# A three-stage transformer layer on 8 cores: where the third stage's weight conversions stand in the GpSimd DMA queue

### Which function is being tuned?

```python
x = x + 0.5 * ffn(layernorm(x))     # "layer 1", p1
x = x + attention(layernorm(x))     # 16 heads, window of 64
x = x + 0.5 * ffn(layernorm(x))     # "layer 3", p3, the same weights as p1

def ffn(xt):                        # D = H = 1024, E = 15 experts, top 3
    shared = relu(xt @ sW1 + sb1) @ sW2 + sb2
    probs  = softmax(xt @ router_W + router_b)
    top_p, top_i = top_k(probs, 3)  # cw: top_p at the three experts, else 0
    h  = relu(einsum('nd,edh->neh', xt, eW1) + eb1)
    ye = einsum('neh,ehd->ned', h, eW2) + eb2
    return shared + einsum('ned,ne->nd', ye, cw)
```

### Which lines change?

The conversions of expert 10 are issued as soon as the last z stores have landed, ahead of all gathers. Those of experts 4 and 8 are issued after the gathers of expert 0 (main and rest), ahead of the main gathers of expert 1; before, all six came behind these. The wait on the z stores and the sizes of all transfers stay as they are; for layer 1 the order is what it was.

```diff
-CONV_1, CONV_A, CONV_3, DIRECT = (12,), (0, 1, 2, 3, 5, 6, 7, 9, 13), (4, 8, 10), (11, 14)
+CONV_1, CONV_A, CONV_3, DIRECT = (12,), (0, 1, 2, 3, 5, 6, 7, 9, 13), (10,), (11, 14)
+CONV_M = (4, 8)
...
                 if not load_x:
                     for j in range(nch - nz, nch):
                         g.wait_ge(*zst[j % nz].at((ps, j)))
-                if load_x:
-                    for e in converted:
-                        for m in range(2):
-                            convert(g, e, m, 0, DC)
+                for e in converted:
+                    for m in range(2):
+                        convert(g, e, m, 0, DC)
...
                 else:
                     gather(main[0], four)
                     gather(rest[0], [0])
-                    gather(main[1], four)
-                    for e in converted:
+                    for e in CONV_M:
                         for m in range(2):
                             convert(g, e, m, 0, DC)
+                    gather(main[1], four)
                     g.wait_ge(*outs.at("base"))
```

### What did one profiled run look like?

The page is one execution under the profiler, slowest core; times in us unless marked ns, Lnnn a source line. Parts: engine busy times, 40 slices in busy tenths (PEclk is TensorE's granted clock), DMA queues, the critical chain, the costliest instruction groups (busy, mean ns, idle before and its releaser), DMA issues. The chain is left out here.

```text
span 2082.7 us, 29993 instructions; the slowest of 8 cores (2015.7 to 2082.7 us)
## 1 busy us (share of the span) xinstructions
PE 1652.0 (79%) x10031; PEld 827.6 (40%) x10206; DVE 644.6 (31%) x1282; ACT 746.7 (36%) x1555; POOL 600.9 (29%) x574
## 2 busy tenths in 40 slices
PE   1778999999999816888889977798502899987986
PEld 0434444444444303444455534333201444443443
DVE  4272121222221253445543343743100222211212
ACT  2512233233233112566776764122200333432332
POOL 3003222232232052444533340001200453433432
PEclk9987899999999957999999989999755999998998
DMA  9998999999999984599897899227999988859774
GB/s 246 222 114 142 206 199 223 199 191 232 221 199 216 201 204 126 121 147 138 140 115 95 104 185 142 49 88 217 197 109 119 222 201 208 219 111 199 180 139 70
DMA packets 127292, 346.48 MB, mean 166 GB/s; under 512 B 20234, under 2 KB 20490, under 8 KB 122772
## 3 DMA queue, kind: packets, MB, share of 16 engines
q0 software_dynamic: 101568, 215.68, 66.3%
q1 hardware_dynamic: 23364, 119.93, 18.1%
q10 hardware_dynamic: 2192, 8.65, 1.3%
HBM read 415.30 MB, written 146.53 MB: 270 GB/s over the span
## 5 line engine op out<-in xcount | busy, mean ns | idle before, releaser
L576 PE MATMUL bk<-m,m 128*128 128x512 bf16 (+1 forms) x2012 | 444.6, 379 | 30.1 <-ACT m L730 9.3
L594 PE MATMUL bk<-m,m 128*128 128x512 bf16 x1794 | 433.0, 391 | 13.1 <-DVE m L1063 9.2
L1153 POOL DMA_INDIRECT m<-zd,m x135 | 142.6, 1056 | 654.7 <-issue 280.0
L576 PEld LDWEIGHTS bk<-m,m 128*128 128x128 bf16 x2048 | 196.2, 100 | 267.1 <-issue 74.2
L1066 DVE TENSOR_SCALAR m<-bk,m 128x512 f32<-128x512 f32 x150 | 109.1, 749 | 527.0 <-PE bk L594 527.0
L594 PEld LDWEIGHTS bk<-m,m 128*128 128x128 bf16 x1856 | 181.3, 100 | 218.2 <-issue 52.1
L730 ACT ACTIVATE m<-bk,m 128x512 bf16<-128x512 f32 (+1 forms) x256 | 169.3, 667 | 252.4 <-PE bk L576 250.2
L704 PE MATMUL bk<-m,m 128*128 128x128 bf16 x1080 | 87.0, 228 | 144.6 <-DMA m<-zd,m 142.5
L802 ACT COPY m<-bk 128x1024 bf16<-128x1024 bf16 x135 | 136.2, 1010 | 151.0 <-PE bk L704 151.0
L349 POOL DMA_DIRECT2D m<-eW x136 | 99.2, 743 | 288.6 <-PE bk L576 167.6
L1161 POOL DMA_INDIRECT out<-m,m x75 | 119.4, 1592 | 154.8 <-DMA out<-m,m 60.5
(11 more groups left out here) (162 smaller groups left out, 1609.2 us busy)
## 6 DMA issues: line engine op xcount, KB each, us to landing
m<-eW POOLq DMA_DIRECT2D x136, 512.0 KB, 16.3
m<-wb SPq DMA_DIRECT2D x32, 2048.0 KB, 17.5
wb<-eW POOLq DMA_DIRECT2D x72, 512.0 KB, 11.2
Yd<-m SPq DMA_DIRECT2D x60, 512.0 KB, 8.4
wb<-eW POOLq DMA_DIRECT2D x8, 2048.0 KB, 99.9
m<-x ACTq DMA_DIRECT2D x4, 2048.0 KB, 22.8
zd<-m SPq DMA_DIRECT2D x32, 256.0 KB, 18.4
out<-m SPq DMA_DIRECT2D x16, 512.0 KB, 2.7
```

Of the source, the lines that this page charges most:

```text
L576: mm = pe.matmul(bank[2 + n % 2][:, 0:w], wt[:, c, dh * P:(dh + 1) * P], XT[:, c, 0:w] if subs[i][2] == 4 else XT5[:, c, :], start=(c == 0 ...
L594: mm = pe.matmul(ybank[q % 3], H[:, c, b * P:b * P + P], wt[:, c, 512 * n:512 * n + 512], start=(c == 0), stop=(c == DC - 1))
L1153: g.indirect_dma_start(xrow[h], None, zd, bass.IndirectOffsetOnAxis(ap=idx[:, b0 + b:b0 + b + 1], axis=0), bounds_check=last_row, oob_is_e ...
```

### How fast was the old version?

| what | value |
|---|---|
| median of 3 runs | 2073.12 us (2069.41 to 2079.04) |
| profiled execution | 2084.22 us; span of the slowest core (core 0) 2082.7 us |
| spans of the 8 cores | 2015.7 to 2082.7 us |
| TensorE busy | 1652.0 us (79%) |
| DMA busy, slices 25 to 27 of 40 (52.07 us each, counted from 0, the first begins at 1301.7 us) | 0.2, 0.2, 0.7 |
| longest wait of TensorE for gathered rows (L704) in layer 3, core 0 | 107.6 us |
| the same on core 3 and core 4 | 97.7 us, 95.4 us |
| TensorE's granted clock, core 0, 1520 to 1600 us | 0.50 |
| DMA share, core 0, 1645 to 1840 us | 0.82 |
| TensorE busy, core 0, 1645 to 1840 us | 177.60 of 195 us |

### Faster or slower?

Faster: a run takes 3.4% less time than it did.

The kernel after the change took 2001.44 us (median of four runs), against 2071.26 us before (median of four, 2065.15 to 2079.04); the ratio is 0.966 with a 95% interval of 0.9585 to 0.9735. The forecast was 1994 us, with a range of 1972 to 2022. One of the four runs after, 2107.39 us, had the cores of one die at a lower granted clock, and such runs, or such cores of a run, are compared with nothing in this document. The three others took 1993.65, 1993.85 and 2009.03 us.

What follows compares the result with a forecast made beforehand. The prediction took GpSimd's in-order DMA queue as the bound where the change acts. The old 107.6 us wait, less about 25 and some 3, gave 80 us (about 70 with quicker cores), taken as 79: 1994 us, range 1972 to 2022.

Steps and rivals of the forecast that it cites:

- A conversion costs 19 us of all 16 engines: In GpSimd's DMA queue, from 1490 to 1600 us: a 2 MiB conversion takes about 19 us, six about 115 us.
- Expert 10's conversions are nearly free at the end of the z stores: Their 38 us run from about 1312 to 1350, with engines 0.2 busy, before the first gathers at 1369.69.
- A new wait of 10 to 35 us, taken as 25, before expert 0's second product: Expert 1's gathers, behind four conversions, land by 1465 to 1490; TensorE asks at 1456.12, so it waits some 10 to 35 us.
- The sum: Core 0: 107.6 less about 25 less some 3 is 80 us gained; about 70 with the quicker cores; 79 taken.
- No conversion is left ahead of the late gather, so the old wait goes: TensorE's 107.63 us wait until 1600.32 goes, as no conversion is left ahead of the rest's gather.
- Some 3 us are given back for weights loaded less far ahead: On core 0, some 3 us come off the gain for weights that were loaded far ahead during the gap.
- The rival that would have made it slower: Slowed conversions hold up expert 1's gathers and out's stores by over 110 us: about 2085 us; chance of slower 0.02.

### Why the forecast of 1994 us held, and which of its terms were off

**The main cause.** In the kernel before, the first gather of expert 2 stood in GpSimd's DMA queue behind six weight conversions, and TensorE stood still for 95 to 108 us on every core (101.8 in the mean), because the gather landed only behind them. The change starts the six conversions earlier, two of them in a stretch in which the DMA engines had nothing to do. The wait for rows fell to 44.3 us, and the stretch from expert 0's first product to expert 2's first transpose from 152.9 to 92.9 us, 60.0 of the 74.2 us by which the mean core ended earlier. Only the position of DMA issues was changed. The two halves made alone give 38.2 us (expert 10) and 34.5 us (experts 4 and 8) on this stretch, 72.7 together against 60.0 for both.

**A conversion costs 19 us of all 16 engines: held.** It was worked out from 12.04 MB moved in 110 us. In the kernel after, the two early ones cost 61.7% of 61 us, 18.8 us each; with only these two moved, the wait fell from 101.8 to 63.6 us, 19.1 us each.

**Expert 10's conversions are nearly free at the end of the z stores: held.** With them alone moved, the stretch from expert 0's first product to expert 2's first transpose became shorter by their full 38.2 us. The runs took 2033.25 and 2027.49 us, 24 and 29 us less than the median of before on the same chip.

**A new wait of 10 to 35 us, taken as 25, before expert 0's second product: the place held, the size did not.** This is the step that failed: it was 44.3 us (40.7 to 46.9). The forecast let the four conversions of experts 4 and 8 end by 1480 us at the latest, 104 us after their start. On the profiled core the last of them landed 122.0 us after its issue at 1369.9, since their queue got only 47.6% of the engines from 1361 to 1500, while SyncE's queue took 48.5% for 16.78 MB:

```profile
L316 POOL DMA_DIRECT2D wb<-eW x6: 859/1014/1290, 1299.0 to 1369.9; - x6
...
DMA to landing us min/median/max: 25.1/56.1/122.0
```

The sum had counted the stores of out and one weight load as competitors; there were four loads. The trace of before already showed the competition. On core 0 the queues' packets, MB and share from 1443 to 1490 us, and the six conversions (first and last issue, then the time to landing), were:

```profile
q1 hardware_dynamic: 719, 9.34, 61.9%
q0 software_dynamic: 1140, 2.48, 38.7%
...
L315 POOL DMA_DIRECT2D wb<-eW x6: 943/1222/1525, 1442.8 to 1446.6; - x6
...
DMA to landing us min/median/max: 60.6/106.8/152.9
```

So the six, 115 us of work at 19 us each, took 157 us from the first issue to the last landing. Until 1490 us SyncE's weight loads went beside them, and their 61.9% of 47 us is 29 of the 42 us more. The price per conversion had been read from 1490 us on, when these loads were nearly done. With 15 of the 16 stores to out left out the wait fell to 21.8 us, so the stores alone cost 22 us. With expert 2's two weight loads held back it fell by 9 us on the four cores of one die. These stores had been free before: they landed in a median of 2.7 us, and in 14.8 us after the change. How the engines were shared was not fixed: GpSimd's queue had 47.6% of them against 48.5% in the stretch after the change, and 38.7% against 61.9% from 1443 to 1490 us before it. The Trainium skill, "DMA: Bandwidth & Descriptors", section "Queues, rings and completion order", says that each engine takes turns between the queue rows that have work for it, a packet at a time. The traces agree in that neither queue was shut out in either stretch.

**No conversion is left ahead of the late gather, so the old wait goes: held,** though the forecast named the wrong gather. What stood behind the conversions was the main block of expert 2, and not the rest of expert 1.

**Some 3 us are given back for weights loaded less far ahead: not seen.** From expert 2's first transpose to the end the mean core took 463.4 us, 8.0 less than before. Of these, 2.4 us lie at the start: before the change this part began right after the long stop, and its first matmuls ran slowly (first row, core 0 before); after it they follow on work (second row, core 5 after):

```profile
1601.13 5.15 PE L594 MATMUL bk<-m,m 128*128 128x512 bf16 x15
...
1526.71 3.62 PE L595 MATMUL bk<-m,m 128*128 128x512 bf16 x16
```

From expert 2's first transpose to the end of expert 1's second product the mean core took 17.7 us before and 15.3 after. For the rest no run shows a cause: the waits of TensorE in the whole part fell by 3.8 us (43.8 to 40.0), and the part took 463.4 to 472.5 us over the six kernels compared.

**Why the time was near all the same: in part luck.** The median was 2001.44 us; three of the four runs took 1993.65, 1993.85 and 2009.03 us, and the forecast was 1994. The forecast's sum was the old wait of 107.6 us, less 25 for the new one and 3 for weights, taken as 79. But the new wait was 19 us longer than those 25. In the profiled execution of 1993.65 us this was offset by the 8.0 us behind expert 2's first transpose and by 6.1 us by which the mean core reached expert 0's first product earlier, and the sum had neither. The 6.1 us are not put down to the change: with expert 10's conversions alone moved, that point came 3.0 us later than before. Part of the 8.0 may be chance as well: the profiled execution of before was a long one (2084.22 us, against a median of 2071.26), and that of after the shortest of the three. Ten runs of the kernel before that were timed on other occasions (medians 2056.91 and 2065.32 us) had their mean core end at 2039.0 us in the middle, and the three runs after at 1979.8: 59 us, which is the 60.0 us of the stretch and not the 79 of the sum.

**The rival that would have made it slower did not occur.** It needed over 110 us of new waits; the wait for rows was 44.3.

**Order or volume.** Is the gain only that bytes were moved in otherwise idle time? No. With the bytes of the whole change and the two conversions of expert 8 put behind expert 1's gathers, the wait for expert 1's rows vanished and one of 29.0 us came for expert 2's: 15 us less wait from the order alone. The volume counts too: with expert 10's conversions put back to that place, 21 of their 38 us returned as waits. The shortening by order was not seen in the time (2000.13 and 2002.14 us): the mean core reached expert 0's first product 5.1 us later and took 8.6 us longer behind expert 2's first transpose, and for most of that no cause is shown.

The Trainium skill, "DMA: Bandwidth & Descriptors", section "SWDGE vs HWDGE vs iDMA", states that a DMA that changes the data type, or one that accumulates, has to be issued from GpSimd; no run here tries a conversion from another engine.

### What carries over to other kernels?

Look for large background transfers in the same queue as small ones that an engine waits for: the small one pays for all that was issued ahead of it, here 19 us per conversion. Move the background work first into a stretch in which the DMA engines are idle; here it cost nothing in the stretch measured. Then try to split it so that part of it stands behind the urgent transfer; here that shortened the wait, and a gain in the time was not seen. When estimating, add up every byte that the other queues move in the new stretch too: beside SyncE's queue GpSimd's got 39% of the engines in one stretch and 48% in another, and stores that had been free became 22 us of wait.

### What did the runs show that I had not expected?

- The stores of out landed in a median of 2.7 us before and 14.8 us after, and with them and the weight loads a queued conversion took about 30 us of elapsed time (122 us for four), against 19 us of engine time; in the kernel before, beside weight loads alone, it was 26 us (157 us for six).
- The loads of two weight matrices, 4.2 MB, cost the gathers only 9 us, while 7.9 MB of stores cost 22 us; by the estimate of about 250 GB/s it would be 17 and 31 us.
- TensorE restarts slowly: after the stop on core 5, where its granted clock was 0.52 from 1448 to 1492 us (the level of 1.2 GHz), the first 16 matmuls took 5.77 us, the next 3.62.

```profile
1448.00:1492.00 44.00, 0.00 (x0) 0.00 (x0) 0.00 (x0) 0.60 (x1) 0.00 (x0) 0.52 1.00 241
1492.00:1526.00 34.00, 32.56 (x169) 15.58 (x170) 7.33 (x10) 11.40 (x18) 13.16 (x10) 0.91 0.72 192
```

The columns are the stretch, the busy us (instructions) of TensorE, its weight loads, VectorE, ScalarE and GpSimd, then the granted clock, the DMA share and GB/s. The clock is 0.91 in the stretch after the stop.
